# Expert weights asked for on GpSimd's queue, and first patches between the two halves of the taps

### What is the reference?

```python
# tokens: concat(x, 4 shifted copies) -> 16x16 convolution -> layer norm -> dense
xs = jnp.concatenate([x, *_shift4(x)], axis=-1)
y = conv_general_dilated(xs, conv_w, window_strides=(16, 16), padding='VALID', ...) + conv_b
h = layernorm(y) * gamma + beta;  h = h @ dense_w + dense_b
# attention inside each image (16 tokens, 8 heads of 16), residual, layer norm
qkv = h @ w_qkv.T;  attn = softmax(q k^T / 4);  ctx = attn v
h = layernorm(h + ctx @ w_o.T)
# 16 experts in 4 groups; at most 2 groups and 2 experts of each are kept for a token
tw = _routing_weights(h, Wr, br, Wgate, bgate)
for e in range(16):
    out = out + tw[:, e:e+1] * ((silu(h @ W1[e]) * (h @ W3[e])) @ W2[e])
h = layernorm(h + out)
```

### What does the change do?

The 16 expert loads leave SyncE's program, where they stood in five places between patches and block copies. GpSimd asks for them instead: experts 0 to 7 once the second quarter's patches have landed, experts 8 to 15 once the last convolution is done, both ahead of its scatters. At the start, the first half of the first quarter's patches is asked for ahead of the second half of the taps instead of behind it.

```diff
@@ block.sync
-            for h in range(2):
+            def load_taps(h):
                 sp.dma_start(tapsum[:, :, 3 * h:3 * h + 3, :], taps[:, :, 3 * h:3 * h + 3, :]).then_inc(taps_in[h], 16)
+
+            load_taps(0)
             sp.dma_start(xcol[:, 0, 0:3, :], xmain[0, :, 0:3, :]).then_inc(x_first, 16)
+            load_taps(1)
             sp.dma_start(xcol[:, 0, 3:6, :], xmain[0, :, 3:6, :]).then_inc(x_in[0], 16)
...
             load_x(1, 1)
 
-            def load_experts(first, last):
-                for e in range(first, last):
-                    sp.dma_start(wall[:, e * WEXP:(e + 1) * WEXP], wexp[e]).then_inc(w_in, 16)
-
-            load_experts(0, 2)
             for q in range(2, NQ):
                 sp.wait_ge(conv_ok, q - 1)
                 load_x(q, q % 2)
...
             blocks(0)
-            load_experts(2, 6)
             blocks(1)
...
-            load_experts(6, 8)
-
-            sp.wait_ge(conv_ok, NQ)
-            load_experts(8, 11)
             keep_rows(0)
             blocks(2)
-            load_experts(11, E)
             keep_rows(1)
             blocks(3)
@@ block.gpsimd
             pool.memset(pT[:, QT:QT + IMG], 0.0).then_inc(zeros, 1)
+
+            def load_experts(first, last):
+                for e in range(first, last):
+                    pool.dma_start(wall[:, e * WEXP:(e + 1) * WEXP], wexp[e]).then_inc(w_in, 16)
+
+            pool.wait_ge(x_in[1], 32)
+            load_experts(0, E // 2)
+            pool.wait_ge(conv_ok, NQ)
+            load_experts(E // 2, E)
+
             def scatter(q, n, done):
```

### Where does the old version spend its time?

How to read it: one execution, slowest core, us unless ns; L and a number is a source line. 1 busy time by engine, 2 the same in 40 slices (tenths; PEclk the granted TensorE clock), 3 DMA queues, 4 the chain that set the end, 5 groups by cost and what they waited for, 6 DMA issues and landing times.

```text
span 343.7 us, 7272 instructions
## 1 busy us (share of the span) xinstructions
PE 262.7 (76%) x2094; PEld 211.8 (62%) x2095; DVE 169.0 (49%) x637; ACT 136.1 (40%) x222; POOL 151.1 (44%) x171
## 2 busy tenths in 40 slices
PE   0378797998894997597976489879999999998000
PEld 0133356756564675486543389869999999998000
DVE  0403305065959486379664244435555555554046
ACT  1001526517541852432120425535665555553032
POOL 8100000000017714751777778745666566666330
PEclk9998998999998999898798889999999999999755
DMA  6999728129395913100104413532333443332533
GB/s 192 300 302 347 251 54 328 58 49 253 121 319 143 405 45 80 51 24 3 48 15 82 107 49 67 82 52 41 49 49 49 54 53 49 52 51 26 129 131 122
DMA packets 37318, 40.24 MB, mean 117 GB/s; under 512 B 11220, under 2 KB 31218, under 8 KB 36912
## 3 DMA queue, kind: packets, MB, share of 16 engines
q1 hardware_dynamic: 27040, 33.96, 32.4%
q0 software_dynamic: 8384, 5.10, 11.1%
q10 hardware_dynamic: 1872, 0.91, 1.1%
HBM read 27.99 MB, written 12.40 MB: 118 GB/s over the span
## 4 chain that ended last, share of the span: by engine, by line
PE 44%; SPq 16%; DMA 14%; DVE 11%; ACT 7%; issue 5%; ACTq 2%; DVEq 0%; POOL 0%; POOLq 0%
PE bank L1291 18%; PE bank L1298 8%; SPq L335 6%; DMA wall<-in_xrim 6%; SPq L340 5%; PE bank L1151 4%; DMA vblkT<-vT 4%; PE bank L1071 4%; DMA wall<-sums_odd 2%; ACT vblk L577 2%; DMA sums_odd<-kblk,ids 2%; PE bank L1092 2%; PE bank L1158 2%; ACT rows L538 1%; PE bank L1109 1%
## 5 line engine op out<-in xcount | busy, mean ns | idle before, releaser
L451 POOL DMA_INDIRECT lists<-rows,idx x64 | 63.2, 987 | 129.5 <-DVE idx L888 111.0
L1291 PE MATMUL bank<-kblk 128*128 128x128 f32 x640 | 81.0, 281 | 7.1 <-ACT kblk L644 4.4
L1291 PEld LDWEIGHTS bank<-kblk 128*128 128x128 f32 x640 | 77.0, 197 | 8.6 <-issue 8.6
L644 ACT ACTIVATE kblk<-wall 128x1024 f32 x40 | 42.2, 1057 | 21.3 <-issue 18.2
L1071 PE MATMUL bank<-wall,wconv 128*128 128x512 f32 (+1 forms) x64 | 32.6, 654 | 17.4 <-DMA wall<-in_xmain 14.5
L634 ACT ACTIVATE vblkT<-bank 128x512 f32<-128x512 f32 x40 | 23.9, 597 | 51.5 <-PE bank L1291 51.5
L1298 PE MATMUL bank<-wall,vblkT 128*128 x320 | 42.7, 276 | 0.7 <-DVE vblkT L962 0.7
L1298 PEld LDWEIGHTS bank<-wall,vblkT 128*128 128x128 f32 x320 | 38.9, 192 | 1.1 <-issue 0.9
L486 POOL DMA_INDIRECT sums_even<-kblk,ids x20 | 31.3, 1563 | 10.1 <-POOL waited L485 4.2
L486 POOL DMA_INDIRECT sums_odd<-kblk,ids x20 | 31.2, 1562 | 9.8 <-issue 8.6
L958 DVE COPY kblk<-bank 128x128 f32<-128x128 f32 x40 | 11.7, 292 | 43.1 <-PE bank L1281 43.1
(11 more groups left out here) (195 smaller groups left out, 331.6 us busy)
## 6 DMA issues: line engine op xcount, KB each, us to landing
wall<-in_wexp SPq DMA_DIRECT2D x16, 768.0 KB, 7.7
wall<-in_xmain SPq DMA_DIRECT2D x3, 1536.0 KB, 10.6
kblk<-lists SPq DMA_DIRECT2D x40, 64.0 KB
wall<-in_taps SPq DMA_DIRECT2D x2, 960.0 KB, 8.5
wall<-in_xmain SPq DMA_DIRECT2D x2, 768.0 KB, 12.8
wall<-in_xrim SPq DMA_DIRECT2D x4, 384.0 KB, 13.8
sums_odd<-filler SPq DMA_DIRECT2D x1, 1088.0 KB, 5.5
kblk<-kT SPq DMA_DIRECT2D x32, 32.0 KB
```

Source lines behind the costliest of these rows:

```text
L451: pool.indirect_dma_start(out=lists, out_offset=bass.IndirectOffsetOnAxis(ap=idx[:, q, n:n + 1].bitcast(U32), axis=0), in_=rows[:, q * TPQ ...
L644: ac.activation(wcur[:, s, :], wall[:, bass.ds(e * WEXP, 2 * HID)], ACT.Copy).then_inc(wc_ok, 1)
L1291: last = T.matmul(bank[2 * s + c8 // HC][:, c8 % HC * P:(c8 % HC + 1) * P], wcur[:, s, c8 * P:(c8 + 1) * P], xT[:, s, :], start=True, stop ...
```

### How fast was the old version?

| | |
|---|---|
| median of three runs | 343.07 us |
| profiled execution: its own time, its span | 345.49 us, 343.7 us |
| busy: PE, DVE, ACT, POOL | 76%, 49%, 40%, 44% of the span |
| chain that ended last, by engine | PE 44%, SPq 16%, DMA 14%, DVE 11%, ACT 7% |
| its largest lines on SyncE's queue and on DMA | SPq L335 6%, DMA wall<-in_xrim 6%, SPq L340 5%, DMA vblkT<-vT 4% |
| expert loads (SyncE) | 16 of 768 KB, median 7.7 us to landing |
| second patches | `xmain` 1536 KB and `xrim` 384 KB a quarter |

### Did it help?

Slower: a run takes 3.9% more time than it did.

The changed kernel takes 356.32 us, the median of four runs (355.12 to 358.68), against 343.88 us of the kernel before timed with it: a ratio of 1.0389, 95% interval 1.0338 to 1.044. It is 12.4 us slower. Between the two profiled executions the span grows from 343.7 to 353.4 us, by 9.7 us; that pair is read here. Ratios compare fast executions alone, and the profiled executions of the kernel before (345.49 us) and, further down, of the kernel with all experts held (348.18 us) count as slow ones of their kernels.

What follows compares the result with a forecast made beforehand. Over the first third, DMA engines bind up to 27 us, then SyncE's block copies; the terms -0.7 - 0.5 + 0.3 + 0.6 = -0.3 us counted as nothing, so 342.8 us was forecast, range 339 to 347.5.

Steps and rivals of the forecast that it cites:

- the price of the collision: First and third blocks' copies: experts in flight beside them were to add 0.3 us and 0.6 us.
- the way to slower: First and third blocks: large expert packets on a second queue hold up every copy, 2.5 us each, ending at 348 us.
- Patches of the second quarter sooner, 0.7 us: Second convolution: without two expert loads ahead, its patches land up to 3 us sooner; 0.7 us counted as gain.
- The first patches earlier: First convolution: starts perhaps 3 us sooner, but its second part waits for the rim at 19.47 us; nothing counted.
- SyncE's issuing given back, 0.5 us in the third block: Third block's key copies: 6.14 us to issue against 5.05 in the first; fewer loads on that queue return about 0.5 us.
- Scatters off the chain: GpSimd's scatters: they start late but off the chain; no time counted.

### Why was the prediction wrong?

It forecast no change, 342.8 us in a range of 339 to 347.5 us. The change made the kernel 12.4 us slower, 356.32 us.

The main cause is that eight expert loads of 768 KB, asked for at once on a second queue, are in flight while SyncE's small block copies are on the chain. The time from asking for the last value copy to its landing, which stands on the chain, grew from 2.64 to 10.18 us in the first block and from 3.37 to 6.96 us in the third, 11.1 us together. With all experts still on GpSimd's queue but held until each block's copies had landed, these steps were 2.64 and 2.14 us and the kernel at most 1.3% slower than before (ratio 1.0051, interval 0.9971 to 1.0131). With only the first eight held, the third block's step stayed at 6.45 us and the kernel was 1.0% slower (1.0051 to 1.0148). So the collision is shown as the cause, and the queue itself accounts for 1.3% at most of the 3.9%.

Experts in flight are not enough by themselves. In the kernel before, too, they filled the engines (share 0.99 from 95 to 101 us) when the third block's copies were asked for at 95.94 us, on the same queue ahead of the copies. But there the DMA share fell from 1.05 in 101 to 102 us to 0.37 in 102 to 103 us, and the last value copy, asked for at 106.56 us, landed in 3.37 us. That fits a stream that lasts as long as the copies as the cause; no run varied its length alone.

**The step that failed** is the price of the collision. The prediction put 0.3 us on the first block and 0.6 us on the third and worked neither out from a row; they cost 7.5 and 3.6 us. It saw the collision, and even named it as the way to slower, at 2.5 us a block. Three things went into the price that it did not count.

1. *When the experts end.* The prediction gave experts 0 to 7 and the third and fourth patches 25 us at 400 GB/s, to 52 us; the last packets of these experts moved at 59 us. While copies and experts shared the engines, the engines were busy all the time and moved only about 300 GB/s. This was the smaller error: an end at 52 us also covers the copies of the first block, all asked for by 50.3 us. The stretches, one of the kernel before and then those after (window, us, busy by engine, granted clock, DMA share, GB/s):

```profile
45.00:48.00 3.00, 3.00 (x8) 1.33 (x7) 0.00 (x0) 0.00 (x0) 0.00 (x0) 1.00 0.20 49
...
42.00:45.00 3.00, 2.97 (x7) 1.43 (x8) 0.00 (x0) 1.27 (x4) 0.00 (x0) 1.00 1.01 406
45.00:48.00 3.00, 3.00 (x8) 1.33 (x7) 0.00 (x0) 0.00 (x0) 0.00 (x0) 1.00 1.01 279
48.00:51.00 3.00, 1.13 (x3) 0.19 (x1) 0.00 (x0) 0.69 (x1) 0.00 (x0) 1.00 1.05 309
51.00:54.00 3.00, 0.00 (x0) 0.00 (x0) 0.00 (x0) 0.00 (x0) 0.00 (x0) 0.61 1.01 303
54.00:57.00 3.00, 2.10 (x40) 1.92 (x44) 0.00 (x0) 0.00 (x0) 0.00 (x0) 0.50 1.05 315
```

After, the share is 1.01 to 1.05 up to 57 us: sixteen full engines, against 0.20 in 45 to 48 us of the kernel before (the first line). TensorE does nothing at all from 51 to 54 us.

2. *What stands ahead of the copies on their own queue.* The fourth patches are asked for 5 us before the copies, on the same queue. Sharing the engines with the experts, their rim landed 13.9 us after its issue instead of 7.5. With experts 0 to 7 asked for only once those patches were in, the rim took 7.4 us again and the first block got 2.4 of its 7.5 us back. The other 5.1 us stayed. As the experts then came in the middle of the copies, the 2.4 us are not the price of the late patches alone.

3. *How a small copy fares beside a stream.* The prediction had no price for it. The traces show two costs. First, a gap: in the third block the copies were asked for from 102.61 us, and up to 106 us the trace shows GpSimd's queue (q0) alone; the first packet of SyncE's queue (q1) moved some 3.5 us after the asking. In the fourth block, with no experts in flight, the copies were asked for from 137.06 us and their first packets moved between 138 and 138.5 us, so about 1 us of the delay is there without experts and some 2.5 us come with them. The queues after, 102 to 106 us, then 107 to 119 us (packets, MB, share):

```profile
q0 software_dynamic: 297, 1.63, 101.5%
...
q0 software_dynamic: 623, 3.36, 86.5%
q1 hardware_dynamic: 493, 0.50, 15.7%
```

Then a slow pace: 0.50 MB in 12 us is 42 GB/s, or 0.79 us for a copy of 32 KB, while SyncE asks for one every 0.63 us (5.05 us for eight). What is lost in the gap is not made up. In the first block the copies went at 47 GB/s, with almost one packet of theirs for each packet of experts, 469 to 473 in 10 us. The Trainium skill, page "DMA: Bandwidth & Descriptors", section "Queues, rings and completion order", says that an engine goes round between the queues that have work for it, packet by packet; the 469 to 473 agree, the 493 to 623 from 107 to 119 us less well. A turn for each queue is no equal share of time: a packet of experts carried 5.5 KB (2.61 MB / 473), one of copies 1 KB (0.47 MB / 469). With each expert asked for in three DMAs instead of one, which made its packets 3.3 KB, the copies went at 55 packets a microsecond instead of 47, and 3.3 us of the first block came back, none of the third. Why SyncE's queue starts so late when a stream of experts is running is open; no run took it apart.

**Patches of the second quarter sooner, 0.7 us.** The first key copy is asked for at 40.23 us instead of 40.98, which looks like a hit, but the mechanism missed and the number is luck. The prediction let these patches land sooner once two expert loads were gone from SyncE's queue. They landed at 26.87 us against 26.96, although the engines were busy only 15% of the time from 23 to 26 us; what held them is not shown. TensorE's wait for them vanished because the first convolution ended later, at 26.67 instead of 24.00 us, so that the second began at 28.01 instead of 26.96 us. It was then shorter, 7.03 us against 8.83. The granted clock from 27 to 33 us was 1.00, against 0.63 and 0.80 in the kernel before, which had run TensorE almost without a break from 14.50 to 25.5 us; the changed kernel idles 4.87 us before 19.95 us. And the six kernels with this same start asked for their first key copy between 40.23 and 41.27 us, more scatter than the gain.

**The first patches earlier.** This was right: the first matmuls start 4 us earlier (10.45 against 14.50 us), the second part still waits for the rim weights (19.95 us), and after the gap it runs slowly (ten matmuls in 6.72 us against 4.53). It counted nothing, and the new order alone gave a ratio of 1.005 (0.9997 to 1.0103).

**SyncE's issuing given back, 0.5 us in the third block.** The key copies there took 5.83 us to issue against 6.14, and the value copies 5.27 against 5.81: 0.8 us. The chain got nothing of it: the last value copy was asked for 10.70 us after the first key copy, against 10.62 before, and it then landed later still.

**Scatters off the chain.** Nothing speaks against it: with all experts held, GpSimd's first scatter started at 115 us instead of 102, and the kernel was at most 1.3% slower than before.

The places add up so. The first key copy is asked for 0.75 us earlier. The time from one block's first key copy to the next block's then grows by 7.5 us in the first block, shrinks by 0.1 us in the second and grows by 3.7 us in the third. That makes 10.35 us at the first key copy of the fourth block (137.06 against 126.71), and 9.7 us are left at the end of the span. The medians differ by 12.4 us because the profiled execution before lay 1.6 us above its median (345.49 against 343.88) and that after 1.2 us below (355.15 against 356.32).

### What carries over to other kernels?

Moving bulk loads to another engine's queue moves the asking, not the work: here both queues together filled the 16 DMA engines (share 1.01 to 1.05). The Trainium skill, page "DMA: Bandwidth & Descriptors", section "Issuing engines are not separate DMA queues", says that DMAs run on the same 16 engines whichever engine asks for them; the share agrees. Before prefetching on a second queue, lay its stretch (bytes over the rate that a shared stretch shows, here 300 and not 400 GB/s) beside the small transfers that stand on the chain, and look at what is ahead of those on their own queue. If they overlap, hold the bulk behind the small transfers' semaphore: one such wait in each of the first three blocks took both long waits away here. It brought the old time back (ratio 1.0051), not a gain.

### What did the runs show of the hardware that was not expected?

- A stream of large loads on one queue kept another queue's small copies back before they took turns: in the changed kernel the first packet moved some 3.5 us after the asking at 102.61 us, against about 1 us in the block without experts. Where the experts were asked for only after the fourth patches, and so arrived in the middle of the copies, SyncE's queue moved 35 packets from 45 to 49 us against 202 of experts.
- Sixteen busy engines moved 406 GB/s with mostly patches and experts (42 to 45 us) and 279 to 315 GB/s with copies of 32 KB mixed in (45 to 57 us).
- The wait for copies cost clock as well. After the 5.77 us without work the 64 score matmuls ran at a granted clock of 0.50, the lower of TensorE's two levels (1.2 GHz), and took 3.64 us instead of 1.95; here the value copies landed later still, so it cost nothing more. With each expert asked for in three DMAs the scores took 3.64 us too, and there they stood on the chain: the values began at once behind them.
